# A two-layer graph network on eight cores: TensorE's idle identity products taken out, and the order of all engines and the PSUM bank tables changed

**Trace summary.** The page is one execution under the profiler, slowest core; times in us unless marked ns, Lnnn a source line. Parts: engine busy times, 40 slices in busy tenths (PEclk is TensorE's granted clock), DMA queues, the critical chain, the costliest instruction groups (busy, mean ns, idle before and its releaser), DMA issues.

```text
span 139.9 us, 2540 instructions; the slowest of 8 cores (137.4 to 139.9 us)
## 1 busy us (share of the span) xinstructions
PE 128.5 (92%) x810; PEld 101.2 (72%) x810; DVE 91.2 (65%) x245; ACT 87.6 (63%) x220; POOL 82.9 (59%) x116
## 2 busy tenths in 40 slices
...
DMA packets 3004, 7.37 MB, mean 53 GB/s; under 512 B 432, under 2 KB 816, under 8 KB 2864
## 3 DMA queue, kind: packets, MB, share of 16 engines
...
HBM read 6.17 MB, written 1.05 MB: 52 GB/s over the span
## 4 chain that ended last, share of the span: by engine, by line
PE 66%; DMA 11%; POOL 8%; DVE 4%; SPq 4%; ACT 2%; issue 2%; ACTq 0%; POOLq 0%; DVEq 0%
PE ps L1175 60%; DMA rows_bc<-in_all 11%; PE ps L1312 3%; SPq L385 1%; DVE deg_bias L592 1%; PE ps L1395 1%; POOL lend L493 1%; POOL h_lo L458 1%; POOL wo L514 1%; POOL late L481 1%; POOL late L486 1%; POOL lend L514 1%; SPq L367 1%; PE ps L1436 1%; SPq L364 1%
## 5 line engine op out<-in xcount | busy, mean ns | idle before, releaser
L458 POOL TENSOR_TENSOR h_lo<-lend,h_hi 128x512 fp32r<-128x512 f32 x12 | 15.6, 1302 | 5.2 <-ACT h_hi L1006 5.2
L1175 PE MATMUL ps<-lend,ht_full 128*128 128x512 f32 x32 | 15.4, 620 | 0.0
L502 POOL TENSOR_TENSOR lend<-lend,zr 128x512 f32<-128x512 f32 x8 | 8.2, 1040 | 10.6 <-DVE zr L697 10.6
L1175 PE MATMUL ps<-wo_hi,h_hi 128*128 128x256 f32 x48 | 14.2, 295 | 0.0
L951 ACT ACTIVATE lend<-ps 128x512 f32<-128x512 f32 x16 | 9.4, 597 | 7.2 <-PE ps L1175 7.0
L1175 PE MATMUL ps<-wo_lo,h_hi 128*128 128x256 f32 x48 | 13.4, 279 | 0.0
L1175 PE MATMUL ps<-wo_hi,h_lo 128*128 128x256 f32 x48 | 13.4, 279 | 0.0
L974 ACT ACTIVATE lend<-lend,zm 128x128 f32<-128x128 f32 x32 | 12.4, 391 | 0.2
L465 POOL TENSOR_SCALAR lend<-lend 128x512 f32<-128x512 f32 x16 | 9.9, 626 | 3.9 <-ACT lend L951 3.7
L686 DVE SCALAR_TENSOR_TENSOR lend<-lend,ps 128x512 f32<-128x512 f32 x12 | 8.1, 683 | 5.0 <-POOL lend L465 5.0
L1175 PE MATMUL ps<-l1w_hi,late 128*128 128x512 f32 x24 | 8.8, 415 | 2.3 <-DVE late L843 2.3
...
## 6 DMA issues: line engine op xcount, KB each, us to landing
...
```

The lines of the kernel that those rows point to most:

```text
L458: pool.tensor_tensor(h2_lo[:, u, :, :].rearrange("p c n -> p (c n)"), h2v[u % 2][:, :], h2_hi[:, u, :, :].rearrange("p c n -> p (c n)").bi ...
L502: pool.tensor_tensor(zn[:, b, :, :], zp[:, b, :, :], zr[p.k][:, b, :].unsqueeze(2).broadcast_to([P, H, P]), ALU.mult).then_inc(S["probs_re ...
L1175: return pe.matmul(out_, lhs, rhs, start=start, stop=stop)
```

**Old kernel.**

- time, median of 2 runs: 142.7 us (141.9 to 143.51)
- the profiled execution: 141.81 us, span of its slowest core 139.9 us
- spans of the 8 cores: 137.4 to 139.9 us
- TensorE busy, products: 128.5 us (92%)
- TensorE busy, weight loads (overlap the products): 101.2 us (72%)
- VectorE, ScalarE, GpSimd busy: 91.2, 87.6, 82.9 us
- chain that ended last: TensorE 66%, DMA 11%, GpSimd 8%, VectorE 4%

**Reference program.**

```python
# x [64,128,256], adj [128,128]; one graph attention block, then one adjacency block, each with residual
def gat(x, adj, W, a):                                  # W: [H,F,O]
    Wh = einsum('bnf,hfo->bhno', x, W)
    f1 = einsum('bhno,ho->bhn', Wh, a[:, :O]); f2 = einsum('bhno,ho->bhn', Wh, a[:, O:])
    e = f1[:, :, :, None] + f2[:, :, None, :]
    e = where(e > 0, e, 0.01 * e); e = where(adj[None, None] > 0, e, -1e9)
    return einsum('bhnm,bhmo->bhno', softmax(e, -1), Wh)

h = maximum(layernorm(x), 0)
g = elu(gat(h, adj, W_heads, a_heads)).transpose(0, 2, 1, 3).reshape(B, N, -1)   # 4 heads
o = elu(gat(g, adj, W_out[None], a_out[None])[:, 0])
y = maximum(o @ w1 + b1, 0) @ w2 + b2 + o
x = x + layernorm(y) * gamma + beta
h = maximum(layernorm(x), 0)
mi, mj = h @ W1[:, :256].T, h @ W1[:, 256:].T
x = x + adj.sum(1)[None, :, None] * (mi + b) + einsum('ij,bjo->bio', adj, mj)
```

**Patch.** All `warm` calls go out of TensorE's list (30 products in five places). The lists of TensorE, VectorE, ScalarE and GpSimd are new, and so are all bank tables, with the `bank_free` waits that belong to them. SyncE's list and every function are unchanged. The splits of the weights (`out_high`, `out_low`, `heads_low`, `ffn_low`) stand later and apart from each other, as do `degree`, `adj_rows` and `deg_weights`, which wait for the loads of the adjacency and the constant rows.

```diff
-GH_BANK = ((1, 2, 3, 5,), (1, 5, 4, 0,), (4, 2, 3, 6,), (4, 6, 0, 5,))
+GH_BANK = ((1, 2, 4, 5,), (2, 6, 5, 7,), (5, 1, 7, 5,), (2, 1, 7, 4,))
...
# GpSimd
-            rstd1(pair(0)); rstd1(pair(1)); rstd1(pair(2)); out_low(0); out_low(1); out_low(2); out_low(3); h_low(pair(2)); ffn_low(0); ffn_low(1)
-            rstd1(pair(3)); soft(pair(0), 0); soft(pair(0), 1); h_low(pair(3)); soft(pair(1), 0); soft(pair(1), 1); soft(pair(2), 0)
...
-            hidden_low(pair(1)); h2_low(pair(3), 1); elu_less(pair(3), 3); h2_low(pair(3), 2); h2_low(pair(3), 3); out_less(pair(2)); rstd2(pair(1))
-            ov_low(pair(2)); scale2(pair(1)); add_beta(pair(2)); add_beta(pair(3)); hidden_low(pair(2)); rstd3(pair(1)); add_bias(pair(1))
-            rstd2(pair(2)); scale2(pair(2)); rstd3(pair(2)); add_bias(pair(2)); rstd2(pair(3)); add_bias(pair(3)); rstd3(pair(3))
+            rstd1(pair(0)); rstd1(pair(1)); rstd1(pair(2)); out_low(0); ffn_low(0); rstd1(pair(3)); soft(pair(0), 0); soft(pair(0), 1)
+            soft(pair(1), 0); elu_less(pair(0), 0); elu_less(pair(0), 1); soft(pair(1), 1); elu_less(pair(0), 2); ffn_low(1); soft(pair(2), 0)
+            elu_less(pair(0), 3); soft(pair(2), 1); out_low(1); elu_less(pair(1), 0); elu_less(pair(1), 1); h_low(pair(2)); h2_low(pair(1), 0)
+            h2_low(pair(1), 1); elu_less(pair(1), 2); soft(pair(3), 0); out_low(2); elu_less(pair(1), 3); h2_low(pair(1), 2); soft(pair(3), 1)
+            out_low(3); elu_less(pair(2), 0); h2_low(pair(1), 3); elu_less(pair(2), 1); out_less(pair(0)); ov_low(pair(0)); h_low(pair(3))
...
+            elu_less(pair(3), 3); add_bias(pair(0)); h2_low(pair(3), 2); h2_low(pair(3), 3); out_less(pair(2)); rstd2(pair(1)); ov_low(pair(2))
+            scale2(pair(1)); add_beta(pair(2)); hidden_low(pair(2)); rstd3(pair(1)); rstd2(pair(2)); add_bias(pair(1)); scale2(pair(2))
+            rstd3(pair(2)); add_beta(pair(3)); rstd2(pair(3)); rstd3(pair(3)); add_bias(pair(2)); add_bias(pair(3))
...
# VectorE
-            selectors(); norm1_stats(pair(0)); norm1_var(pair(0)); heads_low(0); heads_low(1); wv_odd(pair(0), 1); norm1_stats(pair(1)); adj_rows()
-            norm1_var(pair(1)); adj_cast(); norm1_stats(pair(2)); degree(); mask_cast(); norm1_var(pair(2)); wv_odd(pair(0), 3); wa_copy()
-            deg_weights(); f_rows_split(pair(0)); l1w_low(); soft_max(pair(0), 0); norm1_stats(pair(3)); soft_max(pair(0), 1); norm1_var(pair(3))
...
+            selectors(); norm1_stats(pair(0)); norm1_var(pair(0)); heads_low(0); wv_odd(pair(0), 1); norm1_stats(pair(1)); norm1_var(pair(1))
+            norm1_stats(pair(2)); norm1_var(pair(2)); adj_cast(); wa_copy(); f_rows_split(pair(0)); wv_odd(pair(0), 3); mask_cast(); l1w_low()
+            norm1_stats(pair(3)); soft_max(pair(0), 0); norm1_var(pair(3)); soft_max(pair(0), 1); f_rows_split(pair(1)); degree()
+            soft_sum(pair(0), 0); adj_rows(); f_rows_split(pair(2)); soft_sum(pair(0), 1); soft_max(pair(1), 0); soft_max(pair(1), 1)
+            soft_sum(pair(1), 0); wv_odd(pair(1), 1); f_rows_split(pair(3)); elu(pair(0), 0); soft_sum(pair(1), 1); heads_low(1); wv_odd(pair(1), 3)
+            deg_weights(); soft_max(pair(2), 0); elu(pair(0), 1); elu(pair(0), 2); soft_max(pair(2), 1); soft_sum(pair(2), 0); soft_max(pair(3), 0)
...
# ScalarE
-            row_selectors(); norm1(pair(0)); ht_copy(pair(0)); heads_high(0); heads_high(1); wv_even(pair(0), 0); wv_even(pair(0), 2); norm1(pair(1))
-            norm1(pair(2)); ht_copy(pair(1)); out_high(0); out_high(1); out_high(2); out_high(3); l1w_high(); h_high(pair(2)); ffn_high()
...
+            norm1(pair(0)); ht_copy(pair(0)); row_selectors(); wv_even(pair(0), 0); heads_high(0); heads_high(1); norm1(pair(1)); norm1(pair(2))
+            wv_even(pair(0), 2); ht_copy(pair(1)); out_high(0); h_high(pair(2)); l1w_high(); ffn_high(); ht_copy(pair(2)); out_high(1)
...
# TensorE
-            warm(16, 0); h_transposes(pair(0)); warm(4, 1); wv_unit(pair(0), 0); wv_unit(pair(0), 1); wv_unit(pair(0), 2); heads_products(0)
-            wv_unit(pair(0), 3); heads_products(1); heads_products(2); h_transposes(pair(1)); heads_products(3); h_transposes(pair(2))
-            score_rows(pair(0), bank_free=(("ht_copied", 0, 1),)); wv_unit(pair(1), 0, bank_free=(("wv_even", 0, 1),))
-            scores(pair(0), 0, bank_free=(("wv_odd", 0, 1),)); scores(pair(0), 1, bank_free=(("wv_even", 0, 2),))
...
-            h2_early(pair(0), 3, 1); warm(2, 2, bank_free=(("scores_leaky", 3, 1),)); prob_transposes(pair(2), 0)
...
-            warm(1, 7, bank_free=(("scores2_leaky", 2, 1),)); ffn(pair(1), 0); ffn(pair(1), 1); wh2_part(pair(3), 0, 1); prob_transposes2(pair(2))
...
-            warm(7, 1, bank_free=(("wh2_copied", 3, 2), ("rows2_third", 3, 1),)); gather(pair(0)); ffn(pair(2), 0); ffn(pair(2), 1)
...
+            h_transposes(pair(0)); wv_unit(pair(0), 0); wv_unit(pair(0), 1); heads_products(0); wv_unit(pair(0), 2); heads_products(1)
+            heads_products(2); wv_unit(pair(0), 3); heads_products(3); h_transposes(pair(1)); score_rows(pair(0))
+            h_transposes(pair(2), bank_free=(("ht_copied", 0, 1),)); score_rows(pair(1), bank_free=(("wv_even", 0, 1),))
+            wv_unit(pair(1), 0, bank_free=(("wv_odd", 0, 1),)); scores(pair(0), 0, bank_free=(("wv_even", 0, 2),))
...
```

More of the change, by code:

```diff
@@ L31 @@
 FULL_OUT = 1
-FFN_BANK = ((2,), (5,), (2,), (4,))
-GH_BANK = ((1, 2, 3, 5,), (1, 5, 4, 0,), (4, 2, 3, 6,), (4, 6, 0, 5,))
[L37 to L51, removed]
+FFN_BANK = ((0,), (5,), (5,), (0,))
+GH_BANK = ((1, 2, 4, 5,), (2, 6, 5, 7,), (5, 1, 7, 5,), (2, 1, 7, 4,))
+H2_BANK = ((3, 2, 6, 5,), (1, 3, 0, 6,), (0, 7, 4, 5,), (0, 3, 1, 2,))
+H3T_BANK = ((0,), (1,), (1,), (4, 3,))
+HIDDEN_BANK = ((6,), (7,), (3,), (5, 7,))
+HT_BANK = ((0,), (6,), (0,), (4,))
+LAST_BANK = ((0,), (2,), (0,), (2, 4,))
+M_BANK = ((1, 2,), (4, 3,), (6, 5,), (7, 1,))
+OUT_BANK = ((6,), (2,), (7,), (2, 6,))
+PROBS_BANK = ((2, 7,), (1, 0,), (0, 4,), (4, 1,))
+PROBS2_BANK = ((1,), (3,), (3,), (7, 3,))
+ROWS_BANK = ((7,), (1,), (7,), (1,))
+ROWS2_BANK = ((4,), (7,), (4,), (5,))
+SCORES_BANK = ((4, 3,), (0, 3,), (4, 0,), (4, 6,))
+SCORES2_BANK = ((1,), (3,), (0,), (7, 0,))
+WA_BANK = 3
+WH2_BANK = ((7, 2,), (3, 2,), (6, 5,), (6, 4,))
 SPLIT_FROM = {"h_hi": FULL, "h_lo": FULL, "gh_hi": FULL, "gh_lo": FULL, "at_lo": FULL, "heads_hi": FULL_OUT, "heads_lo": FULL_OUT}
@@ L536, in _ @@
[L536 to L539, removed]
@@ new lines, in _ @@
+            elu_less(pair(2), 2); h2_low(pair(2), 0); h2_low(pair(2), 1); hidden_low(pair(0)); elu_less(pair(2), 3); h2_low(pair(2), 2)
+            add_beta(pair(0)); h2_low(pair(2), 3); rstd2(pair(0)); out_less(pair(1)); scale2(pair(0)); elu_less(pair(3), 0); add_beta(pair(1))
+            ov_low(pair(1)); h2_low(pair(3), 0); elu_less(pair(3), 1); rstd3(pair(0)); elu_less(pair(3), 2); hidden_low(pair(1)); h2_low(pair(3), 1)
+            elu_less(pair(3), 3); add_bias(pair(0)); h2_low(pair(3), 2); h2_low(pair(3), 3); out_less(pair(2)); rstd2(pair(1)); ov_low(pair(2))
@@ new lines, in _ @@
+            deg_weights(); soft_max(pair(2), 0); elu(pair(0), 1); elu(pair(0), 2); soft_max(pair(2), 1); soft_sum(pair(2), 0); soft_max(pair(3), 0)
+            soft_sum(pair(2), 1); at_low(pair(2), 0); elu(pair(0), 3); soft_max(pair(3), 1); elu(pair(1), 0); elu(pair(1), 1); wh2_scores(pair(0))
+            at_low(pair(2), 1); gh_low(pair(2), 0); soft_sum(pair(3), 0); gh_low(pair(2), 1); rows2_copy(pair(0)); soft_sum(pair(3), 1)
+            elu(pair(1), 2); gh_low(pair(2), 2); gh_low(pair(2), 3); soft_max2(pair(0)); elu(pair(1), 3); soft_sum2(pair(0)); soft2(pair(0))
@@ new lines, in _ @@
+            at_low(pair(3), 0); out_elu(pair(0)); elu(pair(2), 0); elu(pair(2), 1); wh2_scores(pair(1)); at_low(pair(3), 1); rows2_copy(pair(1))
+            hidden_whole(pair(0)); elu(pair(2), 2); gh_low(pair(3), 0); soft_max2(pair(1)); elu(pair(2), 3); soft_sum2(pair(1)); soft2(pair(1))
+            add_b2(pair(0)); norm2_stats(pair(0)); norm2_var(pair(0)); gh_low(pair(3), 1); gh_low(pair(3), 2); gh_low(pair(3), 3); out_elu(pair(1))
+            residual2(pair(0)); elu(pair(3), 0); norm3_stats(pair(0)); norm3_var(pair(0)); wh2_scores(pair(2)); rows2_copy(pair(2)); elu(pair(3), 1)
@@ new lines, in _ @@
+            hidden_whole(pair(1)); soft_max2(pair(2)); elu(pair(3), 2); soft_sum2(pair(2)); soft2(pair(2)); add_b2(pair(1)); elu(pair(3), 3)
+            h3t_low(pair(0)); norm2_stats(pair(1)); norm2_var(pair(1)); out_elu(pair(2)); wh2_scores(pair(3)); residual2(pair(1)); rows2_copy(pair(3))
+            add_mi(pair(0), 0); hidden_whole(pair(2)); norm3_stats(pair(1)); soft_max2(pair(3), 0); norm3_var(pair(1)); soft_max2(pair(3), 1)
+            mj_low(pair(0), 0); mj_low(pair(0), 1); soft_sum2(pair(3), 0); add_mi(pair(0), 1); soft_sum2(pair(3), 1); soft2(pair(3), 0)
@@ new lines, in _ @@
+            soft2(pair(3), 1); add_b2(pair(2)); norm2_stats(pair(2)); norm2_var(pair(2)); result(pair(0)); h3t_low(pair(1)); out_less_here(pair(3), 0)
```

(112 more changed lines are left out.)

60 lines of the change are left out of this document (18 added, 42 removed).

**Effect.** The edit cost 2.0% of the run time.

The changed kernel takes 144.55 us (median of 11 runs, 144.02 to 145.17) where the kernel before took 142.41 us beside it (10 runs): a ratio of 1.0195, 95% interval 1.0157 to 1.0233. It is slower. Two of those ten runs, 158.55 and 158.74 us, fell in a slower state in which the cores of one die show a lower clock; every ratio here compares fast runs alone, so it is not the quotient of the medians. The span of the slowest core of the changed kernel is 142.6 us; TensorE is busy 124.1 us of it (87%), VectorE 93.8, ScalarE 86.3, GpSimd 83.1 us.

A forecast was written before the change was run, and what follows sets the result against it. The prediction took TensorE to bound the kernel, never idle between 30 and 100 us. Its terms, 1.7 - 3 - 1 - 0.6, gave about 3 us less, cut by a third to 2 us: 139.8 us, between 136.8 and 143.3.

The forecast's parts named there:

- 1 us for new waits: Whole kernel: a third taken off the roughly 3 us gain, for new waits in a fully packed order, leaving 2 us.
- The cold start: TensorE's start: without the 16 identity products, the clock's slow start falls on pair 0's products, plus 1.7 us.
- The hole at 22 us: TensorE idles 2.7 us while deg_bias awaits constant rows; clock 0.83 costs up to 1.7 us more; 3 us gained.
- the 4.4 us of idle time and clock together: Around 22 us: 2.7 us idle TensorE plus up to 1.7 us from its lower clock; most of it can go.
- The tail: Chain through GpSimd at the end: an add_beta of 1.22 us moves behind the last statistics, minus about 1 us.
- The feared fall of the clock in the tail: Tail gap: with nothing to hold it up, TensorE's clock falls, costing 1.7 us or more.
- The other side: TensorE's clock falls at start and tail, 1.7 us or more each, first splits await loads: 145 us; slower: chance 0.19.
- the three removed products in the middle: Middle of TensorE's list: the identity products removed there give 0.6 us.

**Why the prediction was wrong.**

The forecast was 139.8 us, 2 us faster than the profiled 141.8 us; the change made the kernel 1.95% slower (144.55 us, ratio 1.0195). Two new costs of about equal size explain it, and each was taken back alone on the chip. The larger: one VectorE operation, yn of pair 1, takes 3.17 instead of 0.61 us because three GpSimd operations in a row hold it; TensorE waits 2.31 us for it, and moving a single GpSimd instruction behind that row brought the kernel from a ratio of 1.0195 to 1.0006 (2.7 us). The other: without the 20 identity products at the start the first real products run at the clock's lower level, and putting them back brought the ratio to 1.0023 (2.4 us). With both edits it is 0.9789 (5.8 us): what is left of the new order is better than the old one by 2.1% (four runs, 0.9726 to 0.9852).

**The step that failed: 1 us for new waits.** The prediction took a third off its gain for waits that a new order might bring, and looked for them in the moved weight splits and in the data that they produce. In the trace of the slowest core the new hole alone is 2.31 us of idle TensorE at 83 us, and the granted clock of 0.67 from 85 to 90 us adds up to 1.7 us; taking the hold away gave 2.7 us of it back. It came from no weight split and from no missing operand: add_beta of pair 0, 1.27 us, now stood between two h2_low operations of GpSimd (the low parts of pair 2's first-layer output), and closed the gap in which VectorE could have run. yn took 3.17 us and ended 0.28 us after the last of the three; with add_beta moved, a gap of 0.20 us was enough, yn took 0.72 us and the clock stayed at 1.00. The Trainium skill ("SBUF — State Buffer", section "Who interferes with whom") states that a VectorE instruction with two SBUF inputs contends with a GpSimd instruction that reads SBUF, and that issue order decides which of the two blocks. The trace agrees on the contention: both of yn's operands lie in SBUF, and its end is tied to GpSimd's end. It does not agree on the order: add_beta (82.35 us) and the last h2_low (83.57 us) started behind yn (81.95 us), yet took 1.27 us each, no longer than elsewhere, and yn was the one that waited. That the two SBUF operands are what makes yn liable to it is argued and not shown; no run moved one of them.

**The cold start: right way, too small.** The estimate was 1.7 us, the excess of the 16 identity products. The trace shows 814 instead of 449 ns for the first eight real products, 2.9 us, and 0.43 us on the transposes ahead of them; 2.4 us came back on the chip. 814 ns is 1.8 times 449 ns, near the ratio of the clock's two levels, 1.2 and 2.4 GHz; TensorE had done nothing before. The Trainium skill ("TensorE: Matmul & The Clock Gate", Part 1) calls the lower level the default that activity releases, and these durations agree.

**The hole at 22 us: seen rightly, credited wrongly.** The idle 2.7 us and the fall of the clock there did go, as forecast: 9.57 of 10 us are busy and the granted clock is 1.00. But the prediction read a gain of 3 us from moving deg_weights and a loss of 1.7 us from the start as two separate terms. They were largely one slack. With the 20 identity products alone taken out of the old order, the slow start filled the hole and cost only 0.7 us (ratio 1.0052). With deg_weights alone moved in the old order, the ratio was 0.9969 (0.9933 to 1.0005): on the slowest core the hole went, and a wait came back 10 us later, at the transposes of pair 3, because GpSimd reached their normalisation at 30.89 us behind seven splits, as late as before (30.59 us). And the 4.4 us of idle time and clock together were those of one core, the slowest of the kernel before (139.9 us). On four other cores of that profile the clock fell to 0.50, its lower level, between 19 and 25 us, while TensorE was busy with transposes and products, and they then waited at most 0.4 us; on the remaining three it stayed at 1.00 and they waited 0.9 to 1.7 us. Those seven cores took 137.4 to 138.8 us. With deg_weights moved the clock was still 0.57 to 0.69 from 20 to 24 us on six of the eight cores, so the wait was not all that brought it down; what else did is open.

**The tail: about right.** From the end of the last three-pass product of pair 3's first-layer output (105.73 us before, 109.68 after) to the end of the last addition (137.67 and 140.34 us) it takes 31.9 us before and 30.7 after on the slowest core, 1.3 us less where 1 was forecast; core by core it is 1.3 to 1.4 us less on seven of the eight and 0.6 us on the other. No run took add_beta of pair 3 alone, so that it is the cause is argued, not shown. The feared fall of the clock in the tail did not come: the granted clock is 1.00 from 110 to 130 us without the seven products.

**The other side.** The prediction's strongest way to a slower kernel named 145 us, by a slow start and a slow tail. The time was close by luck: only the start is in it; the rest was the held VectorE operation. With both costs taken back the new order gains 2.1%, 3.0 us; less 1.3 us of the tail, some 1.7 us, an estimate, are left for the hole at 22 us and the three removed products in the middle, where the prediction counted 3.6 us. How they divide was not separated.
